# VectorE's order in the second combined quad: fold and difference, then the next sums of h, then the residual tiles

## What was changed

In the second quad (q == 2) VectorE makes the fold and the difference, then the sums of h for the third quad, and then the residual tiles 4 and 5. Before, those two tiles stood at the end of the first quad, ahead of the second quad's fold, and the sums stood behind the second quad's two corrections of the residual tiles. The other quads keep their order, and no instruction is added or removed.

```diff
@@ -956,13 +956,16 @@
                     dv.drain()
                     dv.tensor_tensor(fold[1][:, :], bank["c"], fold[0][:, :],
                                      ALU.subtract).then_inc(s_part, 1)
-                    if q == 1:
-                        prep(2)
-                        prep(3)
+                    if q == 2:
+                        a_sums_12(q + 1)
+                        a_sums_rest(q + 1)
+                    if q <= 2:
+                        prep(2 * q)
+                        prep(2 * q + 1)
                     dv.drain()
                     dv.tensor_tensor(x11, x11, fold[0][:, :], ALU.subtract)
                     dv.tensor_tensor(x22, x22, fold[1][:, :], ALU.add).then_inc(s_fold, 1)
-                    if q + 1 < NQ:
+                    if q != 2 and q + 1 < NQ:
                         a_sums_12(q + 1)
                         a_sums_rest(q + 1)
                     dv.drain()
@@ -980,9 +983,6 @@
                     dv.drain()
                     dv.wait_ge(s_mm2, products_done(q, "m7"))
                     dv.tensor_tensor(yr[i1][:, lo], x11, bank["c"], ALU.add).then_inc(s_ep, 1)
-                    if q == 1:
-                        prep(4)
-                        prep(5)
 
                 dv.drain()
                 dv.wait_ge(s_mm1, 3 * NF)
```

## The computation

```python
xn = layernorm(x)                       # x: 8 x 2048 x 1024
a  = xn + SSM(layernorm(xn)) @ W_out.T + b_out
h  = gelu(xn @ ternary(W1).T + b1)      # 4096 wide, exact gelu
f  = h @ ternary(W2).T + b2
out = x + a + f
```

## Baseline

| | before |
|---|---|
| time, median of 3 | 579.76 us (578.63 to 580.98) |
| the profiled execution's own time | 579.54 us |
| span of its slowest core (core 5) | 577.6 us |
| spans of the eight cores | 571.4 to 577.6 us |
| TensorE busy (slowest core) | 553.0 us, 96% |
| VectorE busy | 378.3 us, 65% |
| ScalarE busy | 241.1 us, 42% |
| TensorE's share of the chain that ended last | 81% |

### Profiler output for the unedited kernel

The page is one execution under the profiler, slowest core; times in us unless marked ns, Lnnn a source line. Parts: engine busy times, 40 slices in busy tenths (PEclk is TensorE's granted clock), DMA queues, the critical chain, the costliest instruction groups (busy, mean ns, idle before and its releaser), DMA issues.

```text
span 577.6 us, 8896 instructions; the slowest of 8 cores (571.4 to 577.6 us)
## 1 busy us (share of the span) xinstructions
PE 553.0 (96%) x3308; PEld 279.0 (48%) x3308; DVE 378.3 (65%) x518; ACT 241.1 (42%) x315; POOL 19.2 (3%) x34
## 2 busy tenths in 40 slices
PE   4788999999999999999999999999997999999997
PEld 0376777776444444444444444444443444444443
DVE  5688888863999500000798999049974985957753
ACT  3668899988434677777344343200000000000000
POOL 6000000000100000000000000000000000000000
PEclk9789999999999999999999999999999899999999
DMA  7979989869789356564079540212219064151411
GB/s 199 192 239 324 316 273 317 300 196 288 248 291 318 128 210 218 199 213 171 1 228 317 184 146 0 74 42 104 74 43 298 23 219 174 45 218 74 147 73 73
DMA packets 21337, 103.95 MB, mean 180 GB/s; under 512 B 2822, under 2 KB 2822, under 8 KB 14384
## 3 DMA queue, kind: packets, MB, share of 16 engines
q1 hardware_dynamic: 17716, 92.04, 48.5%
q0 software_dynamic: 3280, 11.27, 6.5%
q10 hardware_dynamic: 300, 0.09, 0.1%
HBM read 88.98 MB, written 16.78 MB: 183 GB/s over the span
## 4 chain that ended last, share of the span: by engine, by line
PE 81%; DVE 8%; DMA 3%; DVEq 2%; issue 2%; ACT 2%; SPq 0%; ACTq 0%
PE pQ L1183 10%; PE pY L1183 10%; PE pX L1183 10%; PE pW L1183 10%; PE pW L1082 7%; PE pW L1199 7%; PE pX L1199 5%; PE pY L1058 5%; PE pQ L1199 5%; PE pY L1199 5%; PE pQ L1192 2%; DMA yr<-scr_yw 2%; DVE w2q L911 2%; PE pQ L1100 1%; PE pY L1192 1%
## 5 line engine op out<-in xcount | busy, mean ns | idle before, releaser
L1183 PE MATMUL pQ<-xT,w1q 128*128 128x512 bf16 x256 | 57.9, 379 | 0.6 <-DVE w1q L875 0.6
L1183 PE MATMUL pW<-xT,w1q 128*128 128x512 bf16 x256 | 57.9, 379 | 0.0
L1183 PE MATMUL pX<-xT,w1q 128*128 128x512 bf16 x256 | 57.9, 379 | 0.0
L1183 PE MATMUL pY<-xT,w1q 128*128 128x512 bf16 x256 | 57.9, 379 | 0.0
L1082 PE MATMUL pW<-woT,yT 128*128 128x512 bf16 x240 | 54.2, 379 | 0.3 <-ACT yws L606 0.3
L690 ACT ACTIVATE fold<-pW 128x512 f32<-128x512 f32 x8 | 4.8, 598 | 112.6 <-PE pW L1199 112.6
L894 DVE TENSOR_REDUCE tot<-ab 128x1 f32<-128x16 f32 x1 | 0.2, 170 | 76.5 <-ACT junk L677 76.5
L794 DVE TENSOR_TENSOR u<-xn,gm 128x1024 bf16<-128x1024 bf16 x80 | 49.5, 686 | 0.2 <-ACT xn L557 0.2
L1058 PE MATMUL pY<-PP,u 128*128 128x128 bf16 x640 | 40.3, 225 | 0.9 <-ACT yT L599 0.9
L1183 PEld LDWEIGHTS pQ<-xT,w1q 128*128 128x128 fp8e4 x256 | 25.0, 98 | 31.0 <-issue 1.1
L1183 PEld LDWEIGHTS pW<-xT,w1q 128*128 128x128 fp8e4 x256 | 25.1, 98 | 30.2
(11 more groups left out here) (170 smaller groups left out, 856.5 us busy)
## 6 DMA issues: line engine op xcount, KB each, us to landing
kr<-w SPq DMA_DIRECT2D x20, 1024.0 KB, 5.7
p<-w SPq DMA_DIRECT2D x13, 1024.0 KB, 7.0
g<-w SPq DMA_DIRECT2D x9, 1024.0 KB, 9.2
gx<-x SPq DMA_DIRECT2D x16, 512.0 KB, 7.3
scr_yw<-yws POOLq DMA_DIRECT2D x16, 512.0 KB, 8.5
xr<-x SPq DMA_DIRECT2D x16, 512.0 KB, 5.2
yr<-scr_yw SPq DMA_DIRECT2D x16, 512.0 KB, 6.0
out<-yr SPq DMA_DIRECT2D x15, 512.0 KB, 3.0
```

The costliest lines, as they stand in the source:

```text
L1183: inst = te.matmul(pA[n % 8], w1q8[:, f * 1024 + k * 128:f * 1024 + (k + 1) * 128], x3[:, k, :, :], start=(k == 0), stop=(k == 7))
```

## Measured

The edit saved 1.2% of the run time.

| | before | after |
|---|---|---|
| time, median | 579.19 us | 572.48 us (571.67 to 573.01) |
| ratio, 95% interval | | 0.9879 [0.985, 0.9908] |
| the profiled execution's own time | 579.54 us | 571.67 us |
| span of the slowest core (core 5 in both) | 577.6 us | 569.8 us |
| spans of the eight cores | 571.4 to 577.6 us | 568.7 to 569.8 us |

The kernel is 1.2% faster.

What follows compares the result with a forecast made beforehand. TensorE was taken to set the time, with one real gap, before the second quad's m7. On the slowest core 4.13 + 2.70 = 6.8 us would go, giving 573.0 us, from 571.2 to 575.0.

Steps and rivals of the forecast that it cites:

- The wait, 4.13 us: Second quad, before its last product m7, slowest core: TensorE's idle 4.13 us waiting for VectorE's difference would go.
- The clock, 2.70 us: Second quad's m7, slowest core: 6.15 us behind the gap at granted clock 0.59 would become 3.45, saving 2.70 us.
- What moves back: VectorE's sums, residual tiles and corrections would end near 440.7, 446.1 and 447.5; some 7 us of slack remain at third-quad m7.
- what the prediction feared most: Third quad: loads landing some 12 us later as stores move, returning the gap and clock drop, giving about 580 us.

## Review

### Why the prediction was right

A quad is a block product that TensorE does in seven products. The prediction said that the last product of the second quad (m7) waits 4.13 us for a difference that VectorE makes late, that the wait also lets TensorE's clock fall and costs 2.70 us more in that product, and that both go: 6.8 us, from 579.76 to 573.0 us. Measured was 572.48 us, against 579.19 for the kernel before: 6.7 us. One name in it is wrong: the product that ends at 443.08 us, just ahead of the wait, is m4 and not m6. No number hangs on that.

**The main cause.** VectorE runs its instructions in the order written, and ahead of the fold (the sum of two copied partial results) and the difference that m7 needs, there stood a residual tile that waited for a load. On the slowest core TensorE was idle for 4.13 us because of it, and m7 then took 2.70 us longer at a lower clock. The chain of work that ended last, in the kernel before, core 5 (start, length, what):

```profile
431.66 11.06 DMA yr<-scr_yw
...
442.81 1.28 DVE xr L919
...
444.17 1.28 DVE xr L922
...
445.60 0.69 DVE fold L955
446.37 0.70 DVE fold L957
447.07 0.14 issue
447.21 6.32 PE pY L1199 x16
```

An 11 us load, two steps of a residual tile and the fold stand on the path that sets the end, though the fold needs neither the load nor the tile. On all eight cores m7 started 4.4 us after the landing of this load, which came between 439.24 and 443.16 us. Why the load takes so long, and lands earlier on some cores, was not tested. The same stretch of the chain after the change is TensorE alone:

```profile
435.30 6.91 PE pQ L1199 x32
442.20 3.45 PE pY L1199 x16
445.66 3.45 PE pX L1199 x16
```

**The wait, 4.13 us: right.** It is gone on all eight cores; it had been 2.7 to 4.9 us in the profile of before. That it hung on when the last load ahead of the fold landed is shown by moving only the second of the two residual tiles behind the difference, and the sums with it: 572.56 us, ratio 0.9868, the whole gain, although VectorE then stood 8.31 us before the first tile.

**The clock, 2.70 us: right in kind and near in size.** On the slowest core m7 took 6.15 us behind the gap, with a granted clock of 0.59 in the 7 us that hold it; after the change it took 3.45 at 1.00. TensorE had done nothing in the gap, and in its second half the clock fell to the lower of its two levels (1.2 of 2.4 GHz): it was 0.50 in each microsecond from 446 to 452, and 1.00 again from 453. With 20 matmuls that nobody needs put into the gap of the old kernel, the difference came as late and the clock did not fall: m7 took 3.45 us on every core and the kernel was faster by 0.32% [0.20%, 0.43%], 1.9 us, at 4.3 us more work. That net gain is less than 2.70, partly because the 4.31 us of matmuls are longer than the wait was on seven of the eight cores in the profile of before; the rest is open. The Trainium skill, "TensorE: Matmul & The Clock Gate", Part 1 (the HAM clock gate), says that the halved clock is the default and that activity of the array releases it; the traces agree, with 0.59 behind the idle gap and 1.00 behind the one filled with 20 matmuls. A gap alone is not enough, though: core 3 of the kernel before stood idle for 2.69 us and kept 1.00.

**What moves back: right to 0.1 us.** The prediction put the end of the sums at 440.7, of the two tiles at 446.1, of the corrections at 447.5 and of VectorE's next difference at 459.6. The second quad began 0.88 us earlier in the profile after (m1 at 421.32, not 422.20), ahead of every instruction that the change moves; less that, they are 439.8, 445.2, 446.6 and 458.7, and the profile has 439.8, 445.1, 446.5 and 458.7. The third quad's m7 starts at 466.21, so 7.5 us of slack stay, and what the prediction feared most, loads some 12 us later that bring the gap back there, did not come.

**What the prediction didn't price.** It took the early place of the sums as something that only had to do no harm. It is about half of the gain. With the tiles moved and the sums left behind them, the kernel gained 0.52% [0.34%, 0.70%], 3.0 us, and not 7: the same load then held the sums, and on the slowest core TensorE stood idle for 2.73 us ahead of the third quad, with a product of 5.11 us behind it. How much is lost so varies: the five times of this kernel run from 573.67 to 576.90 us. With the sums moved and the tiles left, it gained nothing (0.9994 [0.9979, 1.0009]). Neither half gives the whole gain alone: the wait for the load has to leave the way of both things that TensorE needs next.

That the time is that of the slowest core of eight matters for the size as well, and the prediction added up core 5 alone. Had a core with nearly as long a span lost little, that core would have set the time after the change. It didn't come to that: with each core's own wait and slow product taken off its span of before (571.4 to 577.6 us), 568.7 to 570.9 remain, so the longest falls by 6.7 us. Measured were 568.7 to 569.8 us in the profile after, the fastest of its four executions; in the others the longest was 570.2 to 571.1. The change took most of the spread away with the wait.

### What to carry to other kernels

Before an engine that runs in written order waits for a load, let it do everything that another engine needs soon and that doesn't need the load; look for the case in the chain of waits as a DMA piece followed by work that doesn't read what the DMA brought. Moving the wait behind the first such thing may only move the gap to the second. Price an idle gap of TensorE with the clock behind it: read from one product's start to the next one's, not from the wait alone.

### What was not expected of the hardware

The length of the gap alone doesn't say whether the clock falls, or for how long. With 12 matmuls put into the gap of the kernel before, 2.38 us of idle time on core 3 left m7 at 3.45 us, from its start to the next product's, and 2.39 us on core 5 made it 5.14:

```profile
447.99 3.61 PE L1199 MATMUL pY<-bs,h 128*128 128x512 fp8e4 x16 [2.38 <-DVE fold L957]
451.44 3.62 PE L1199 MATMUL pX<-bs,as 128*128 128x512 fp8e4 x16
```

```profile
446.75 5.30 PE L1199 MATMUL pY<-bs,h 128*128 128x512 fp8e4 x16 [2.39 <-DVE fold L957]
451.89 3.62 PE L1199 MATMUL pX<-bs,as 128*128 128x512 fp8e4 x16
```

In the kernel before, 2.69 us on core 3 cost nothing more, 4.13 us on core 5 made m7 6.15 us long, and the longest gap, 4.89 us on core 6, made it 5.04. So the second half of such a gap's price varies from core to core, and no run here says what decides it.
